# Two adapter layers in fp32 products on one Trainium2 core: layer 0 with the weight blocks held and the x columns streamed, layer 1 interleaved four groups later

### What does this kernel compute?

```python
# x: (64, 32, 512) float32; ids0: (64,) in 0..15; ids1: (64,) in 0..23
w = L0_weight[ids0]                                  # (64, 512, 512)
x = x + einsum('bsi,boi->bso', x, w)
base_out = einsum('bti,oi->bto', x, W) + b
lora_h   = einsum('bti,bir->btr', x, lora_As[ids1])  # rank 16
lora_out = einsum('btr,bro->bto', lora_h, lora_Bs[ids1])
x = x + base_out + lora_out * 2.0
```

### Which lines change?

Layer 0 is turned round. A 128x128 block of the adapter's weights is the held operand, and the adapter's turned x columns stream past it, so the result comes out turned already. There are always 16 groups of columns, at run-time positions but of fixed widths: at most 6 rows of the batch (192 columns), and for the last groups as many as the sorted order can still have. Rows that a group computes beside its own go to a dump area or are overwritten by their own group. High and low x are streamed in one product of twice the width; the low weights get a product of one width. The identity is added to the weights, on GpSimd, in place of the addition of x. The low parts of the weights are all made on VectorE. Layer 1's tiles are interleaved with the groups, four groups later. The loops are unrolled. x comes by plain DMAs at addresses read from the plan's table. A loop at the end does all rows again if an adapter has more than 6; with the inputs timed it runs zero times.

```diff
+CAP = 6
+LAG = 4
+def widest(v):
+    return CAP if v < 2 else min(CAP, B // (v - 1))
+def tiles_before(v):
+    return min(TILES, -(-min(CAP * (v + 1), B) // G))
+def turned_in(v):
+    return range(tiles_before(v), tiles_before(v + 1)) if v + 1 < NA else range(0)
...
 # TensorE
-                    pe.matmul(Y[q][:, :], xT_hi[:, q, xc], w_hi[:, half, c, :], start=(c == 0), stop=False)
-                    pe.matmul(Y[q][:, :], xT_hi[:, q, xc], w_lo[:, half, c, :], start=False, stop=False)
-                    mm = pe.matmul(Y[q][:, :], xT_lo[:, q, xc], w_hi[:, half, c, :], start=False, stop=(c == C - 1))
+            def window(v, at):
+                turns = list(turned_in(v))
+                k, n = v % 2, widest(v) * T
+                pe.wait_ge(x_lo_ready, tiles_before(v))
+                for ob in range(C):
+                    if ob in (1, 2) and turns:
+                        turn_x(turns.pop(0))
+                    if ob == 3 and v >= LAG - 1 and v % 2 == 1:
+                        turn_a((v - LAG + 1) // 2)
+                    if ob % 2 == 0:
+                        h = ob // 2
+                        pe.wait_ge(w_lo_ready, 2 * v + h + 1)
+                        if half_before(v, h) >= 0:
+                            pe.wait_ge(x1_lo_ready, half_before(v, h) + 1)
+                    bank = banks(v, ob // 2)[:, ob % 2, :]
+                    two = bank.rearrange("p (s n) -> p s n", s=2)[:, :, 0:n]
+                    block_o = slice(P * ob, P * ob + P)
+                    for c in range(C):
+                        pe.matmul(two, w_hi[:, k, c, block_o], xx[:, :, c, bass.ds(at, n)], start=(c == 0), stop=False)
+                        mm = pe.matmul(bank[:, 0:n], w_lo[:, k, c, block_o], xx[:, 0, c, bass.ds(at, n)],
+                                       start=False, stop=(c == C - 1))
+                    if ob % 2 == 1:
                         mm.then_inc(mm_half, 1)
...
+            for v in range(NA):
+                window(v, at[v % 4])
+                if v >= LAG and v % 2 == 0:
+                    lora_h((v - LAG) // 2)
+                    base(v - LAG)
+                if v > LAG and v % 2 == 1:
+                    adapted(v - LAG - 1)
+                    base(v - LAG)
+                    adapted(v - LAG)
+            lora_h(PAIRS - 2)
+            turn_a(PAIRS - 1)
+            base(TILES - 4)
+            lora_h(PAIRS - 1)
+            base(TILES - 3)
+            adapted(TILES - 4)
+            base(TILES - 2)
+            adapted(TILES - 3)
+            base(TILES - 1)
+            adapted(TILES - 2)
+            adapted(TILES - 1)
...
 # ScalarE
+            def take_x1(v, h, to):
+                n = widest(v) * T
+                act.wait_ge(mm_half, 2 * v + h + 1)
+                act.activation(xx[:, 0, 2 * h:2 * h + 2, bass.ds(to, n)], banks(v, h)[:, :, 0:n], ACT.Copy)\
+                    .then_inc(x1_hi_ready, 1)
...
 # VectorE
+            def split_w(v, h):
+                dve.wait_ge(w_hi_ready, 2 * v + h + 1)
+                dve.tensor_tensor(w_lo[:, v % 2, :, obs], w_raw[:, i % NW, :, obs], w_hi[:, v % 2, :, obs],
+                                  ALU.subtract).then_inc(w_lo_ready, 1)
+            def take_left(v, h, to):
+                dve.wait_ge(x1_hi_ready, 2 * v + h + 1)
+                dve.tensor_tensor(left[:, obs, 0:n], banks(v, h)[:, :, 0:n], xx[:, 0, obs, bass.ds(to, n)],
+                                  ALU.subtract).then_inc(left_ready, 1)
+            def take_x1(v, h, to):
+                dve.wait_ge(left_ready, 2 * v + h + 1)
+                dve.tensor_tensor(xx[:, 1, obs, bass.ds(to, n)], left[:, obs, 0:n], banks(v, h)[:, :, 2 * P:2 * P + n],
+                                  ALU.add).then_inc(x1_lo_ready, 1)
...
+            for v in range(NA):
+                for i in turned_in(v):
+                    split_x(i)
+                for h in range(2):
+                    take_left(v, h, to[v % 4])
+                    if v == 0:
+                        split_w1(h)
+                    if v + 2 < NA:
+                        split_w(v + 2, h)
+                    take_x1(v, h, to[v % 4])
+                    if h == 0 and v >= LAG - 1 and v % 2 == 1:
+                        split_a((v - LAG + 1) // 2)
+                if v >= LAG and v % 2 == 0:
+                    own_h((v - LAG) // 2)
+                    split_h((v - LAG) // 2)
+                    split_b(v - LAG)
+                    split_b(v - LAG + 1)
+                if v > LAG and v % 2 == 1:
+                    take_out(v - LAG - 1)
+                    take_out(v - LAG)
...
 # GpSimd
-                pool.tensor_tensor(lo_flat[:, bass.ds(half + 2 * D, 2 * D)], raw_flat[:, bass.ds(raw + 2 * D, 2 * D)],
-                                   hi_flat[:, bass.ds(half + 2 * D, 2 * D)], ALU.subtract).then_inc(w_lo23_ready, 1)
+            def add_identity(i):
+                pool.wait_ge(w_in[i % NW], 16 * (i // NW) + 16)
+                pool.tensor_tensor(blocks, blocks, ident.unsqueeze(1).to_broadcast([P, C, P]), ALU.add).then_inc(w_diag, 1)
```

More of the change, by code:

```diff
@@ L73, in two_adapter_layers @@
         mf = sb("mf", [B, NPLAN])
[L74 to L91, removed]
-        m16 = sb("m16", [B, 32])
[L93 to L97, removed]
+        eq2 = sb("eq2", [B, 2, B])
+        m16 = sb("m16", [B, 32])
+        small = sb("small", [B, 18])
+        CNT, WITHIN, TWO, ABOVE2, KEY0, KEY1, KEY2, KEY, LEAD, LEAD2, RANK, BEFORE, VISIT, TO, FROM, RANK0, LIMIT0, LIMIT = range(18)
+        diag = sb("diag", [B, 2 * B + 1])
+        ahead = sb("ahead", [B, 2, B])
+        place = sb("place", [B, B])
+        of_visit = sb("of_visit", [B, NA])
+        table = sb("table", [1, NTABLE], i32)
+        rows = sb("rows", [P, TILES], i32)
+        odd_part = sb("odd_part", [P, TILES])
+        even_part = sb("even_part", [P, TILES])
+        lora_rows = sb("lora_rows", [P, TILES], i32)
         w_raw = sb("w_raw", [P, NW, C, D])
@@ L137, in two_adapter_layers @@
+        PA = ctx.enter_context(nc.psum_tensor("PA", [P, C, D], f32))
+        PB = ctx.enter_context(nc.psum_tensor("PB", [P, C, D], f32))
+        Hb, S = PB[:, 2, :], PB[:, 3, :]
+        bc_ps = PB[0:B, 0, 0:2 * B + 1]
+        table_ps = PB[0:1, 1, 0:NTABLE]
+        row_ps = PA[0:1, 0, 0:B]
+        rows_ps = PA[:, 1, 0:TILES]
+        lora_ps = PA[:, 2, 0:2 * TILES]
+        s_cst, s_meta, s_bias = sem("s_cst"), sem("s_meta"), sem("s_bias")
         w_in = [sem(f"w_in{k}") for k in range(NW)]
-        x_in = [sem(f"x_in{k}") for k in range(4)]
+        x_in = [sem(f"x_in{k}") for k in range(NX)]
@@ L139, in two_adapter_layers @@
         a_in = [sem(f"a_in{k}") for k in range(2)]
-        b_in = [sem(f"b_in{k}") for k in range(2)]
-        o_out = [sem(f"o_out{k}") for k in range(4)]
+        b_in = [sem(f"b_in{k}") for k in range(NB)]
+        o_out = [sem(f"o_out{k}") for k in range(NO)]
         s_plan = sem("s_plan")
[L143 to L147, removed]
@@ L187, in two_adapter_layers @@
[L187 to L218, removed]
@@ L220, in all_pairs, with x_bank, banks @@
[L220 to L227, removed]
+        def x_bank(i):
+            return Hb if i < 2 * LAG and i % 2 == 0 else S
+        def banks(v, h):
+            if v <= LAG:
+                k = (2 * v + h) % 3
+                return PB[:, 0:2, :] if k == 2 else PA[:, 2 * k:2 * k + 2, :]
+            return PA[:, 2 * h:2 * h + 2, :]
@@ new lines, in half_before, with y_of, load_values @@
+        def half_before(v, h):
+            if v <= LAG:
+                return 2 * v + h - 3
+            return {(LAG + 1, 0): 2 * LAG + 1, (LAG + 1, 1): 2 * LAG - 1}.get((v, h), 2 * v + h - 2)
+        def y_of(t):
+            return PB[:, t % 2, :] if t < NA - LAG else PA[:, t - NA + LAG, :]
+        def load_values(eng, names, column, n, lo, hi):
+            regs = [eng.alloc_register(f"{names}{k}_{eng.engine.name}") for k in range(n)]
+            eng.load(regs, table[0:1, column:column + n])
+            return [eng.snap(r, min_val=lo, max_val=hi) for r in regs]
@@ L229, in _, with redo_count, x_tile_in @@
+        def redo_count(eng):
+            return eng.value_load(table[0:1, T_REDO:T_REDO + 1], min_val=0, max_val=B)
+        def x_tile_in(eng, i):
+            at = load_values(eng, f"row{i}_", T_ROW + G * i, G, 0, (B - 1) * T)
+            for j in range(G):
+                eng.dma_start(x_tok[T * j:T * j + T, i % NX, :], x[bass.ds(at[j], T), :]).then_inc(x_in[i % NX], 16)
         @block.sync
@@ L242, in report @@
[L242 to L253, removed]
-            issued1, issued3 = sp.alloc_register("issued1"), sp.alloc_register("issued3")
@@ new lines, in _, with adapter_in @@
+            sp.wait_ge(row_ready, 1)
+            x_tile_in(sp, 0)
+            sp.wait_ge(table_ready, 1)
+            x_tile_in(sp, 2)
+            redo = redo_count(sp)
+            def adapter_in(v, a):
+                i = item(v)
+                if i - NW == W1_ITEM:
```

(253 more changed lines are left out.)

596 lines of the change are left out of this document (221 added, 375 removed).

### Where does the old version spend its time?

How to read it: one execution, slowest core, us unless ns; L and a number is a source line. 1 busy time by engine, 2 the same in 40 slices (tenths; PEclk the granted TensorE clock), 3 DMA queues, 4 the chain that set the end, 5 groups by cost and what they waited for, 6 DMA issues and landing times.

```text
span 193.1 us, 3930 instructions
## 1 busy us (share of the span) xinstructions
PE 162.1 (84%) x854; PEld 127.6 (66%) x855; DVE 113.4 (59%) x160; ACT 87.1 (45%) x119; POOL 128.4 (66%) x110
## 2 busy tenths in 40 slices
PE   0397999979997987599969778999999999999900
PEld 0365777757675765388646557888888888888700
DVE  3749755525353798126929987565675756665310
ACT  2175663754545776138757534244442434532100
POOL 0489968586776887866888887886867668634030
PEclk9999999999999999979999999999999999999985
DMA  5969998737364666475452214556354463722020
GB/s 152 343 238 417 350 363 322 277 110 272 114 257 162 229 240 238 153 309 221 171 190 54 54 54 120 168 205 165 137 188 137 141 184 136 189 84 95 17 109 0
DMA packets 8028, 35.56 MB, mean 184 GB/s; under 512 B 1360, under 2 KB 1552, under 8 KB 5840
## 3 DMA queue, kind: packets, MB, share of 16 engines
q0 software_dynamic: 5200, 17.04, 27.2%
q1 hardware_dynamic: 2816, 18.38, 25.9%
HBM read 31.23 MB, written 4.19 MB: 183 GB/s over the span
## 4 chain that ended last, share of the span: by engine, by line
POOL 35%; issue 28%; PE 17%; DVE 7%; POOLq 5%; DMA 3%; DVEq 1%; ACT 0%
POOL out L366 9%; POOL w_lo L325 8%; POOL b_raw L303 7%; POOL row_at L286 6%; PE Y L520 5%; PE Y L522 4%; PE Y L521 4%; POOL a_raw L303 4%; DVE y_tok L677 3%; POOLq L206 2%; DMA x_tok<-x,rows 2%; PE XT L488 2%; POOL x_tok L290 2%; DMA mt<-meta 1%; PE YT L498 1%
## 5 line engine op out<-in xcount | busy, mean ns | idle before, releaser
L520 PE MATMUL Y<-w_hi,xT_hi 128*128 128x512 f32 x88 | 40.8, 463 | 11.8 <-POOL w_lo L325 10.5
L325 POOL TENSOR_TENSOR w_lo<-w_raw,w_hi (+1 forms) x16 | 38.9, 2430 | 0.7 <-ACT w_hi L406 0.3
L522 PE MATMUL Y<-w_hi,xT_lo 128*128 128x512 f32 x88 | 35.2, 400 | 0.0
L521 PE MATMUL Y<-w_lo,xT_hi 128*128 128x512 f32 x88 | 35.0, 398 | 0.0
L366 POOL DMA_INDIRECT out<-o_tok,rows x16 | 21.9, 1370 | 18.9 <-DVE o_tok L739 16.2
L677 DVE TENSOR_TENSOR y_tok<-Y,x_tok 128x512 f32<-128x512 f32 x22 | 15.2, 692 | 28.8 <-PE Y L522 28.8
L520 PEld LDWEIGHTS Y<-w_hi,xT_hi 128*128 128x128 f32 x88 | 16.8, 191 | 22.8 <-POOL w_lo L325 13.4
L684 DVE TENSOR_TENSOR w_lo<-w_raw,w_hi (+1 forms) x16 | 30.1, 1881 | 2.5 <-ACT w_hi L402 2.4
L290 POOL DMA_INDIRECT x_tok<-x,row_at x20 | 19.8, 988 | 16.2 <-POOL row_at L286 16.2
L565 PE MATMUL Y<-w_hi,x_hi 128*128 128x512 f32 x64 | 25.7, 401 | 0.0
L567 PE MATMUL Y<-w_hi,x_lo 128*128 128x512 f32 x64 | 25.0, 391 | 0.0
(11 more groups left out here) (96 smaller groups left out, 268.2 us busy)
## 6 DMA issues: line engine op xcount, KB each, us to landing
w_raw<-weights SPq DMA_DIRECT2D x16, 1024.0 KB, 4.8
w_raw<-w SPq DMA_DIRECT2D x1, 1024.0 KB, 4.9
x_tok<-x,row_at POOLq DMA_INDIRECT x20, 3.7
b_raw<-lora_b,lora_rows POOLq DMA_INDIRECT x16, 3.5
bias_sb<-bias SPq DMA_DIRECT2D x1, 256.0 KB, 2.6
out<-o_tok,rows POOLq DMA_INDIRECT x16, 2.9
cst<-consts SPq DMA_DIRECT2D x1, 194.0 KB, 2.5
a_raw<-lora_a,lora_rows POOLq DMA_INDIRECT x8, 3.4
```

The costliest lines, as they stand in the source:

```text
L325: pool.tensor_tensor(lo_flat[:, bass.ds(half + 2 * D, 2 * D)], raw_flat[:, bass.ds(raw + 2 * D, 2 * D)], hi_flat[:, bass.ds(half + 2 * D, ...
L520: pe.matmul(Y[q][:, :], xT_hi[:, q, xc], w_hi[:, half, c, :], start=(c == 0), stop=False)
L521: pe.matmul(Y[q][:, :], xT_hi[:, q, xc], w_lo[:, half, c, :], start=False, stop=False)
L522: mm = pe.matmul(Y[q][:, :], xT_lo[:, q, xc], w_hi[:, half, c, :], start=False, stop=(c == C - 1))
```

### How fast was the old version?

| what | value |
|---|---|
| measured, median of 3 | 194.96 us (194.21 to 198.78) |
| span of the profiled execution (its own time isn't listed apart from the three) | 193.1 us |
| TensorE busy | 162.1 us (84%), x854 |
| VectorE busy | 113.4 us (59%) |
| ScalarE busy | 87.1 us (45%) |
| GpSimd busy | 128.4 us (66%) |
| first transpose of x on TensorE (L488) | at 13.04 us |
| TensorE busy from 100 to 120 us | 17.02 of 20 us |
| TensorE busy from 120 to 180 us (layer 1) | 20.00 of 20 us in each of three stretches |
| distance of two pairs in layer 1 (stores at 135.31, 143.58, 151.86 us) | 8.3 us |
| TensorE busy from 180 to 193.1 us | 3.35 us |
| mean granted TensorE clock | 0.976 |
| HBM read, written | 31.23 MB, 4.19 MB |

### What was predicted before the run?

TensorE was taken to set the end, with VectorE the limit in the first four groups. Start 14.5 + layer 0 72 + layer 1 66 + waits 11 + last output 10 = 173.5 us, plus 1.5 for the median: 175 us, range 166 to 190.

### Did it help?

Change in run time: +10.7%.

The change makes the kernel slower: 215.8 us, the median of 4 runs (214.72 to 216.82), against 195.19 us before. The ratio is 1.107 (95% interval 1.1015 to 1.1126). The forecast was 175 us, 166 to 190 us.

What follows compares the result with a forecast made beforehand.

Steps and rivals of the forecast that it cites:

- The prediction's rival: Layer 0's 192-column fp32r products at about a quarter of the wide rate, 0.34 us each: 225 us; slower overall had chance 0.25.
- the main argument: TensorE's layer 0, from about 13 to 117 us before, would need 72 us by streaming 16 groups.
- 14.5 (start): Time ahead of layer 0's work on TensorE, put at 14.5 us.
- 72 (layer 0): TensorE in layer 0: 66 us for 16 groups' products, plus 16 tile turns of 0.36 us.
- 66 (layer 1): Layer 1 keeps its work on TensorE: 8 x 8.3 us = 66 us.
- 11 (waits): TensorE's loss to VectorE: 8 us in the first four groups, perhaps 3 us later.
- 10 (last output): The last output at the kernel's end, taken as unchanged at 10 us.
- The narrow product: Layer 0's product of 192 columns in a 6-row group, 16 a group, at 0.09 to 0.1 us each.
- VectorE's work: Splits of whole weight blocks, four drains of about 0.55 us and a 0.7 us x split: 5.5 to 6.5 us a group.
- the forecast's claim that it limits the first groups: VectorE is the limit in the first four groups, with layer 1's own split on top: 8 us lost.

### Why was the prediction wrong?

**The main cause: a loop with a count of zero ran once.** The change closes with a loop that computes all rows again if an adapter has more than 6. The prediction took it for no work, because the largest adapter has 6 rows and the count is 0. Its sum has no term for it. The body ran once all the same: in the trace of the changed kernel all output has landed at 182.7 us of 213.2 us, and the 30.5 us behind that are one pass of this loop. They hold a fetch of two 1 MB blocks and 66 TensorE instructions, at a mean granted clock of 0.61. With the loop left out and nothing else changed, the kernel took 186.92 us, 0.958 of the kernel before. With the loop under a condition on its count it took 187.65 us. With the count set to 1 instead of 0 it took 214.7 us, and the trace still showed one pass, which is what a test behind the body would give. The failed step is the reading of the diff, not a size: `Fori(0, n)` was read as a loop that a zero skips.

**What was held likeliest to make it slower was not the cause.** The prediction's rival was that fp32r products under 256 columns run at a quarter of the wide rate, 0.34 us for 192 columns, and that this would give 225 us. The time came near that, for another reason. A pair of 384 and 192 columns takes 0.287 us (16 of them a group of 4.6 us); the rival needed 0.51 us. A forecast that ended on that side would have had the wrong cause.

**Layer 0 with held weights is faster, as forecast, but by less.** The direction of the main argument holds once the pass is gone: 187 us, which is inside the stated range of 166 to 190 us but 12 us above the forecast. The forecast span was 14.5 (start) + 72 (layer 0) + 66 (layer 1) + 11 (waits) + 10 (last output) = 173.5 us. The span without the loop is 183.7 us, and it divides so:

| term | forecast | in the trace without the loop |
|---|---|---|
| first product of layer 0 starts | 14.5 us | 19.65 us |
| layer 0's products and turns | 72 us | 16 x (12 x 0.287 + 2 x 0.26 + 2 x 0.23) + 14 x 0.36 = 75.8 us (16 pairs in each of 12, 2 and 2 groups, and the 14 turns of x tiles that come behind the first product) |
| layer 1 | 66 us | 8 x 8.28 = 66.2 us (its products start 0.23 and 0.12 us apart, as before) |
| last product's end to the span's end | 10 us | 183.7 - 175.9 = 7.8 us |
| waits and lower clock, what is left | 11 us | 14.3 us |

- *The narrow product was priced too low.* It was put at 0.09 to 0.10 us, by its columns. With the high product at 0.445 ns a column (0.171, 0.142 and 0.114 us), pairs of 0.287, 0.26 and 0.23 us leave 0.115 us for the low product at 192, 160 and 128 columns alike. Cutting it to half that width, without the loop, left the time at 186.67 us against 186.92 us, and the pairs where they were, where pricing by columns asked for 177 us. The error is 4.8 us over layer 0: its products take 70.8 us and not 66. The Trainium skill (TensorE: Matmul & The Clock Gate, section LDWEIGHTS) gives the load of a held operand as its columns divided by 1.2, in ns; an estimate by it is 107 ns for 128 columns. The 115 ns of the trace lie near that, but four transposes, each with a load of 128 columns, start 90 ns apart, below it. So that the load is what makes the floor is not shown.
- *The start was put 5 us too early.* The forecast's 14.5 us lie before even the first product of the kernel before (15.20 us; its first transpose starts at 13.04 us). Now x comes as four DMAs a tile, issued behind 3 MB of weights, and TensorE waited until 16.2 us for it; that the weights ahead are what held it was not tested. In the trace of the changed kernel the first product started at 18.2 us.
- *The waits were near the forecast in size, but only partly of its kind.* They are 14.3 us against 11 us, and the forecast laid all 11 us on VectorE. In the trace without the loop TensorE stood still eight times behind its first product of layer 0, 7.9 us in all, each time, by the profile, until an instruction of VectorE ended. An estimated 4 us more went in two stretches, from 19.65 to 24.8 us and from 38.5 to 41.9 us, in which pairs started 0.53 us apart instead of 0.287 us. The forecast has no term for these. The granted clock is 0.50 in the second; in the first the profile has it at 1.00, so what slowed that one is open.
- *VectorE's work was priced well, but the weights came late to it.* A group takes it two splits of 1.28 us, four drains of 0.55 us and an x split of 0.69 us, 5.4 us against the forecast's 5.5 to 6.5 us. In the trace of the changed kernel TensorE stood 6.0 us before the third group, whose weights were issued at 21.6 us and landed 8.4 us later. By the order of its program VectorE splits them before it finishes the first group's result, and TensorE waits for that. Then TensorE ran at the lower level of its clock, with pairs 0.54 us apart; the mean granted clock is 0.56 from 34 to 40 us. The first product started at 18.2 us there and at 19.65 us without the loop, but the third group at 34.25 and 32.9 us, so the late start and the wait behind it don't simply add up.

**What stays open** is what sets the first 60 us. Two remedies were tried on the kernel without the loop. Issuing the weights ahead of x moved the waits and gave 187.91 us. Taking 64 small DMAs off SyncE's queue gave 189.36 us. So neither the order nor the number of issues on that queue alone explains them. Two candidates are left, and no run tested either. In the trace of the changed kernel the DMA engines are, from 20 to 34 us, busy 90 to 95% of the time and move 260 to 275 GB/s, which would fit a limit in the transfers themselves. And VectorE is busy 24.05 of the 26 us from 34 to 60 us, which would fit the forecast's claim that it limits the first groups, once their weights are there.

### What carries over to other kernels?

Before pricing a loop with a run-time count, ask whether its count can be zero and what a zero does; if that isn't known, put it under a condition, which cost nothing measurable here. (The kernel before has one of its own loops with a run-time count, on SyncE, under such a condition: `sp.If(n > NW)`.) Read the groups of a new trace for lines that should have no executions at all, and the last slices for work behind the last store. And price a product of few columns that needs a new held block by the floor measured for one: here, under about 260 columns (0.115 us at 0.445 ns a column), narrower was not cheaper.

### What did the runs show of the hardware?

- An fp32r product with a new 128x128 held block cost about 0.115 us, whether it streamed 64, 96, 128, 160 or 192 columns. This is the distance of two wide products, with the narrow one between them, less the wide product's own columns at 0.445 ns each. Transposes of f32 blocks, each with its own load, still start 0.09 us apart, so that floor is not one for every kind of instruction.
- One unprepared pass at the end is dear: 66 TensorE instructions took from 193.8 to 210.3 us after 16 us of idle, with a granted clock of 0.50 (1.2 GHz) from 190 to 200 us. 16 plain f32 products of 32 columns, two instructions each in the trace, cost 7.0 us, 0.44 us a product, and 4.4 us went by between the last store's landing and the last issue of the pass's five loads.
